# The expert stage written out tile by tile, with 71 tiles in place of 72

### What is the reference?

```python
def _L0_ffn_ref(x, router_w, w_gate, w_up, w_down):
    xt = x.reshape(-1, D)                                # 4096 tokens x 256
    logits = xt @ router_w.T                             # 8 experts
    topk_vals, topk_idx = jax.lax.top_k(logits, TOP_K)   # TOP_K = 2
    g = jax.nn.sigmoid(topk_vals)
    g = g / (g.sum(axis=-1, keepdims=True) + 1e-10)
    out = jnp.zeros_like(xt)
    for e in range(E):
        ge = jnp.sum(jnp.where(topk_idx == e, g, jnp.zeros_like(g)), axis=-1)
        h = jax.nn.silu(xt @ w_gate[e]) * (xt @ w_up[e])
        out = out + ge[:, None] * (h @ w_down[e])
    return out.reshape(B, S, D)

...
x = x + _L0_xcond_ref(_layernorm(x), ctx_1024, ctx_1024, condB_tau[:, None], fside_BxS2_0, ...)
x = x + _L0_ffn_ref(_layernorm(x), router_w, w_gate, w_up, w_down)
```

### What was edited?

The loop is gone and every lap is written out, so that every number of a lap is a constant. On TensorE the place of the weights is loaded into registers once for each tile and kept until its down matmuls; before, a lap loaded it again for the tiles that crossed the lap's edge. The number of tiles goes from 72 to 71, the most that 8192 rows in eight regions can need, and the tables and the last waits follow.

```diff
@@ -37,7 +37,7 @@
 NG, GPI, NR = NB // RB, SPI // G // RB, 22
 RING = 2 * RB
 REG = TOK + P
-NT = 2 * TOK // P + NE
+NT = 2 * TOK // P + NE - 1
 ROWS = NE * REG + NE * P
 PW = D + 2
 SCALE = 0.25
@@ -194,7 +194,7 @@
         te_i = sb("te_i", [1, NT], I32)
         tw_i = sb("tw_i", [1, NT], I32)
         upto_i = sb("upto_i", [1, NE], I32)
-        lap_i = sb("lap_i", [1, NT], I32)
+        lap_i = sb("lap_i", [1, TPI * (NT // TPI + 1)], I32)
         lap_f = sb("lap_f", [1, NT])
         changes = sb("changes", [1, NT])
         others_i = sb("others_i", [1, NT], I32)
@@ -293,13 +293,7 @@
 
         def tile_blocks(eng, step):
 
-            for it in (-1, 0, 1):
-                for loc in range(TPI):
-                    step(it, loc)
-            with eng.Fori(2, NT // TPI - 1) as it:
-                for loc in range(TPI):
-                    step(it, loc)
-            for it in (NT // TPI - 1, NT // TPI):
+            for it in range(-1, NT // TPI + 2):
                 for loc in range(TPI):
                     step(it, loc)
 
@@ -336,7 +330,7 @@
                 sp.wait_ge(weights_in, 32 * (p + 1))
 
             for i in range(TPI):
-                sp.wait_ge(y_out[i], 16 * NT // TPI)
+                sp.wait_ge(y_out[i], 16 * ((NT - 1 - i) // TPI + 1))
 
         def experts_pool(pool):
             def step(it, loc):
@@ -363,7 +357,7 @@
                     else:
 
                         others = pool.value_load(others_i[0:1, bass.ds(it * TPI + t - 1, 1)], min_val=16,
-                                                 max_val=16 * NT // TPI)
+                                                 max_val=16 * (NT // TPI + 1))
                         pool.wait_ge(y_out[(t - 1) % TPI], others)
                     pass_waits(pool)
                     pool.indirect_dma_start(
@@ -455,21 +449,11 @@
                 loaded = pe.value_load(tw_i[0:1, bass.ds(it * TPI + t, 1)], min_val=32, max_val=32 * NE)
                 return w0, loaded
 
-            def column_at(it, t):
-
-                if not inside(it, TPI, t, NT):
-                    return None
-                return pe.value_load(te_i[0:1, bass.ds(it * TPI + t, 1)], min_val=0, max_val=(SLOTS - 1) * 2 * EW),
-
             held = {}
 
             def step(it, loc):
-                if loc == 0:
-                    held[-2] = column_at(it, -2)
-                    if inside(it, TPI, 0, NT):
-                        held[0] = ring_at(it, 0)
-                    else:
-                        held[-1] = column_at(it, -1)
+                if it == 0 and loc == 0:
+                    held[0] = ring_at(it, 0)
 
                 t = loc + 1
                 if inside(it, TPI, t, NT):
@@ -482,7 +466,7 @@
 
                 t = loc
                 if inside(it, TPI, t, NT):
-                    w0, loaded = held[loc]
+                    w0, loaded = held[it * TPI + t]
                     pe.wait_ge(weights_in, loaded)
                     pe.wait_ge(xst_ready, it * TPI + t + 1)
                     if inside(it, TPI, t - 2, NT):
@@ -494,10 +478,8 @@
                                                 W[:, bass.ds(w0 + (b * EW + (2 * k + n) * F), F)],
                                                 start=(k == 0 and i == 0), stop=(k == KC - 1 and i == 2))
                     ins.then_inc(gu_done, 1)
-                    if loc == 0:
-                        held[-1] = column_at(it, -1)
-                    if loc + 1 < TPI:
-                        held[loc + 1] = ring_at(it, t + 1)
+                    if inside(it, TPI, t + 1, NT):
+                        held[it * TPI + t + 1] = ring_at(it, t + 1)
 
                 t = loc - 1
                 if inside(it, TPI, t, NT):
@@ -510,7 +492,7 @@
 
                 t = loc - 2
                 if inside(it, TPI, t, NT):
-                    w0 = held[t][0]
+                    w0 = held[it * TPI + t][0]
                     pe.wait_ge(ht_ready, it * TPI + t + 1)
                     if inside(it, TPI, t - 1, NT):
                         pe.wait_ge(y_ready, it * TPI + t)
@@ -689,7 +671,7 @@
             const(pool.memset(V[:, :, :, :, :], 0.0))
             pool.wait_ge(pool_const, 14)
             const(pool.memset(V[:, :, :, :, E:E + 1], 1.0))
-            const(pool.iota(lap_i[:, :], [[16, NT // TPI], [0, TPI]], base=0, channel_multiplier=0))
+            const(pool.iota(lap_i[:, :], [[16, NT // TPI + 1], [0, TPI]], base=0, channel_multiplier=0))
 
             def step(it, loc):
                 ul, s, j, w = loc // 8, loc % 8, loc % G, loc % 16
@@ -1019,7 +1001,7 @@
             dve.tensor_scalar(te_i[:, :], place[:, :], float(2 * EW), None, ALU.mult).then_inc(table_step, 1)
 
             dve.wait_ge(pool_const, 16)
-            dve.tensor_copy(lap_f[:, :], lap_i[:, :]).then_inc(table_step, 1)
+            dve.tensor_copy(lap_f[:, :], lap_i[:, 0:NT]).then_inc(table_step, 1)
             dve.tensor_tensor(changes[:, 0:NT - 1], te_f[:, 1:NT], te_f[:, 0:NT - 1], ALU.is_gt).then_inc(table_step, 1)
             dve.wait_ge(table_step, TABLE - 1)
             dve.scalar_tensor_tensor(out=others_i[:, 0:NT - 1], in0=changes[:, 0:NT - 1], scalar=16.0,
```

### What did one profiled run look like?

One profiled execution on the slowest core, in us unless ns is written; L12 is line 12 of the kernel. 1 busy time (PEld: TensorE's weight loads), 2 busy tenths in 40 slices (PEclk: granted clock), 3 DMA queues, 4 the chain that ended last, 5 costly groups with the idle time before them and its releaser, 6 DMA issues.

```text
span 759.5 us, 20699 instructions
## 1 busy us (share of the span) xinstructions
PE 685.1 (90%) x6795; PEld 594.0 (78%) x6796; DVE 403.9 (53%) x962; ACT 333.7 (44%) x648; POOL 349.8 (46%) x533
## 2 busy tenths in 40 slices
PE   4699999999999999986159999999999999999994
PEld 3588888888888888875048888888888888888884
DVE  5366677677677676755514444444344443444442
ACT  2367676767676767664023232332223322233230
POOL 3235357757576767565601334333332433333333
PEclk8899999999999999998569999999999999999998
DMA  5223527181927263531866364643636363233220
GB/s 148 53 103 154 183 112 268 63 320 51 325 67 275 90 243 108 197 139 42 192 223 215 54 191 82 166 108 52 211 55 212 56 211 55 50 53 52 46 34 9
DMA packets 54284, 100.02 MB, mean 132 GB/s; under 512 B 7352, under 2 KB 44480, under 8 KB 50624
## 3 DMA queue, kind: packets, MB, share of 16 engines
q1 hardware_dynamic: 29824, 72.10, 27.0%
q0 software_dynamic: 13440, 16.86, 12.9%
q10 hardware_dynamic: 10944, 10.04, 5.1%
HBM read 53.79 MB, written 46.24 MB: 132 GB/s over the span
## 4 chain that ended last, share of the span: by engine, by line
PE 82%; ACT 5%; issue 5%; DVE 3%; POOL 2%; DMA 1%; ACTq 1%; POOLq 0%; SPq 0%; DVEq 0%
PE PS L493 27%; PE PS L519 13%; PE PS L1248 5%; PE PS L1188 5%; PE PS L508 4%; PE PS L1222 4%; PE PS L1194 3%; PE PS L1255 3%; PE PS L1207 3%; PE PS L1241 2%; PE PS L480 2%; PE PS L1266 2%; DVE W L906 1%; PE PS L1331 1%; PE PS L1298 1%
## 5 line engine op out<-in xcount | busy, mean ns | idle before, releaser
L369 POOL DMA_INDIRECT out_dram<-V,META x72 | 111.6, 1550 | 239.5 <-issue 121.9
L493 PE MATMUL PS<-W,XST_high 128*128 x576 | 188.4, 408 | 0.0
L427 DVE TENSOR_TENSOR w_raw<-PS,w_raw 128x512 f32<-128x512 f32 x72 | 49.9, 693 | 188.5 <-ACT w_raw L402 185.5
L493 PEld LDWEIGHTS PS<-W,XST_high 128*128 128x128 f32 x576 | 104.2, 191 | 20.2
L402 ACT ACTIVATE w_raw<-PS 128x512 f32<-128x512 f32 x72 | 43.0, 597 | 175.0 <-PE PS L493 175.0
L493 PE MATMUL PS<-W,XST_low 128*128 x288 | 114.4, 397 | 0.0
L519 PE MATMUL PS<-W,HST_high 128*128 x576 | 111.4, 291 | 0.8 <-DVE V L442 0.8
L1065 ACT ACTIVATE AT<-PS,delta_col 128x1024 f32<-128x1024 f32 x64 | 71.4, 1115 | 55.6 <-PE PS L1207 55.6
L519 PEld LDWEIGHTS PS<-W,HST_high 128*128 128x128 f32 x576 | 88.1, 189 | 1.1 <-issue 1.0
L854 DVE TENSOR_REDUCE NM<-PS 128x8 f32<-128x1024 f32 x64 | 78.1, 1221 | 13.4 <-PE PS L1200 11.1
L519 PE MATMUL PS<-W,HST_low 128*128 x288 | 81.2, 282 | 0.0
(11 more groups left out here) (168 smaller groups left out, 1284.5 us busy)
## 6 DMA issues: line engine op xcount, KB each, us to landing
split_weights<-W SPq DMA_DIRECT2D x14, 1536.0 KB, 7.3
W<-split_weights SPq DMA_DIRECT2D x14, 1536.0 KB, 8.6
XP<-routed_rows ACTq DMA_DIRECT2D x72, 129.0 KB, 2.4
X<-in_x_dram SPq DMA_DIRECT2D x16, 256.0 KB, 2.8
CTX<-in_ctx_dram SPq DMA_DIRECT2D x16, 256.0 KB, 3.1
w_raw<-in_L_ffn_w_gate_dram SPq DMA_DIRECT2D x8, 512.0 KB
w_raw<-in_L_ffn_w_up_dram SPq DMA_DIRECT2D x8, 512.0 KB
w_raw<-in_L_ffn_w_down_dram SPq DMA_DIRECT2D x8, 512.0 KB
```

The costliest lines, as they stand in the source:

```text
L369: pool.indirect_dma_start(out_by_token, bass.IndirectOffsetOnAxis(ap=META[:, t % TPI, 1:2].bitcast(U32), axis=0), YS[:, t % TPI, :], None, ...
L427: dve.tensor_tensor(HS[:, t % 2, :], bank(2 * (t % 2) + 1), SG[:, t % 2, :], ALU.mult).then_inc(h_ready, 1)
L493: ins = pe.matmul(bank(2 * (t % 2) + n), XST[a][:, t % 2, k * P:(k + 1) * P], W[:, bass.ds(w0 + (b * EW + (2 * k + n) * F), F)], start=(k ...
```

### What were the times without the change?

| | before |
|---|---|
| median of 3 runs, us | 769.04 (765.43 to 769.54) |
| profiled execution, us | 761.27 |
| its span, us | 759.5 |
| mean granted clock of TensorE | 0.966 |
| TensorE matmul busy, us | 685.1 (90%) |

### What did the forecast say?

The prediction took TensorE to bound the expert stage; 4.9 us for the tile plus 7.2 us for six loop edges made 12.1 us, so 769.04 became 756.9 us, likeliest 756.5, range 750 to 762.

### Faster or slower?

The edit saved 1.5% of the run time.

| | before | after |
|---|---|---|
| median, us | 768.46 (765.43 to 769.54, 6 runs) | 754.57 (750.81 to 758.73, 6 runs) |
| ratio to before | | 0.9849 (95% interval 0.9813 to 0.9885) |
| profiled execution, us | 761.27 | 757.59 |
| its span, us | 759.5 | 755.9 |
| TensorE matmul busy, us | 685.1 | 685.6 |

The kernel is faster by 1.5%. By the medians that is 13.9 us, by the ratio 11.6 us (8.8 to 14.4). The two profiled spans, however, differ by only 3.6 us. Both can be true, because the profiled executions differ in the attention stage as well, which the change does not touch. So the expert stage is compared by itself here. The ratios given leave out one execution of 876.57 us (laps written out, 72 tiles) and one of 2263 us (before), which were far slower than all others of the same kernel.

The account below looks back on a forecast made before the run.

Parts of the forecast that it names:

- TensorE bounds the stage, the other engines' loads and waits cost nothing: Expert stage: TensorE is on the path for almost every piece; VectorE, ScalarE and GpSimd table loads and register waits cost nothing.
- Six edges of the loop at 1.2 us each, 7.2 us in all: TensorE at the expert loop's passes: idle issue time twice and slower first matmuls, 1.2 us per edge, 7.2 us saved.
- Unrolled tiles show no such gap at a lap boundary: Expert stage's unlooped part: no gap at lap boundaries; a tile starts 4.87 us after the one before (417.11 to 421.98).
- The fill and drain stay as they are, so the tile is worth 4.9 us: Expert pipeline: dropping one tile of 72 leaves its fill and drain unchanged and saves 4.9 us.
- Straight code that stalls on its fetches: Instruction queues fetching 71 straight tiles: about 35 stalls of 2 us cost 70 us, near 830 us; slower by over 0.5%: 0.05.
- The sum: Whole kernel: 4.9 us for the tile plus 7.2 us for the edges, 12.1 us off 769.04, giving 756.9 us.

### Why was the prediction right, and which of its steps were off?

**The outcome.** Forecast were 756.5 us with a range of 750 to 762; measured were 754.57. The main cause is shown: TensorE sets the pace of the expert stage (from the second tile's transposes to the end of the span), and the kernel before lost 7.3 us there at the boundaries of eight-tile laps and 4.87 us on a 72nd tile. With the laps written out alone (old register loads, 72 tiles) the kernel took 0.9899 of before (0.9861 to 0.9937) and the stage was 6.6 us shorter; with the tile alone dropped it took 0.9960 (0.9928 to 0.9993) and the stage was 3.1 us shorter. The whole change made the stage 12.06 us shorter.

**TensorE bounds the stage, the other engines' loads and waits cost nothing.** Right for the loop. With the loop kept on ScalarE, VectorE and GpSimd and TensorE's laps written out (71 tiles), the stage took 360.2 us; the other way round 366.5 us, with all six of TensorE's gaps at lap boundaries. It does not hold at the very end, where GpSimd's adds count (below).

**Six edges of the loop at 1.2 us each, 7.2 us in all.** Right in size: the stage before spent 7.34 us over steady tiles of 4.873 us, the stage after -0.29. The prediction put this down to "the edges of the loop" and looked no further, and that reading was too narrow. A body of two laps, which runs three times in place of six, kept 7.07 us; and only five of the six edges follow a branch back, while the first, at the loop's entry, has none and still cost 1.03 us. What the trace shows at a boundary is a queue of work on TensorE's sequencer: a branch (0.21 us), then three register loads of 0.30 us, each with 0.15 us of register arithmetic and its checks, about 2.5 us together, against matmuls in hand for about 2.4. Writing the laps out alone took 6.2 of the 7.3 us, although the three loads stayed, so it is the loads together with the waits and places worked out from the loop's register that made the gap; how the two share it was not tried apart. The 1.15 us that were left stood at the same boundaries (up to 5.54 us from tile to tile). With the registers loaded once for each tile no boundary was longer than its neighbours, with 71 tiles or with 72; but in the one run with 72 every tile took 0.5% longer, for a reason that stays open.

**Unrolled tiles show no such gap at a lap boundary.** The piece that it names, 417.11 to 421.98 us, lies inside a lap. The one boundary between written-out laps in the kernel before begins 4.87 us later, and it takes 4.93 us, so the step holds there:

```profile
426.85 0.22 PE PS L480 x2
...
431.78 0.22 PE PS L480 x2
```

It does not hold in every program: with the old register loads such boundaries took up to 5.54 us with 72 tiles, and 5.37 us at the same place as above when the loop was kept with 71.

**The fill and drain stay as they are, so the tile is worth 4.9 us.** This step missed by 0.6 us. TensorE is done 4.87 us sooner, but the tail, from VectorE's last rows to the end of the span, grew from 8.71 to 9.31 us; it was 9.15 to 9.31 in all four kernels that ran with 71 tiles and 8.34 to 8.71 in the four with 72. The end of GpSimd's adds into the output, first before, then after (start, length, engine, line, operation, output<-inputs, count, idle before and what ended it):

```profile
747.78 1.54 POOL L369 DMA_INDIRECT out_dram<-V,META  x1 [3.12 <-issue]
750.24 1.54 POOL L369 DMA_INDIRECT out_dram<-V,META  x1 [0.92 <-issue]
753.03 1.54 POOL L369 DMA_INDIRECT out_dram<-V,META  x1 [1.25 <-DMA out_dram<-V,META]
```

```profile
743.58 1.54 POOL L363 DMA_INDIRECT out_dram<-V,META  x1 [3.10 <-DMA out_dram<-V,META]
747.56 1.54 POOL L363 DMA_INDIRECT out_dram<-V,META  x1 [2.44 <-DVE V L436]
749.40 1.54 POOL L363 DMA_INDIRECT out_dram<-V,META  x1 [0.30 <-issue]
```

The last two adds are 2.79 us apart before and 1.84 after. VectorE gave the last rows at 750.79 and 746.59, so the last add started 2.24 us behind them before and 2.81 after; from there to the end are 6.5 us in both. The trace shows what held them. Where the expert changes, and at the first tile past all rows, the kernel lets an add wait until the add before it has landed, and the chain of waits after the change goes through such a landing:

```profile
743.58 3.13 DMA out_dram<-V,META
746.71 0.02 issue
```

The rows of the 70th tile were begun at 744.13 us, and its add started at 747.56, 0.85 us behind this landing and 3.43 us behind its rows, where the six adds ahead of it came 1.91 us behind theirs; the line above names VectorE as the end of that idle time, but its rows had long been there. The last add then followed 1.84 us later, right behind it in GpSimd's own stream. All four kernels with 71 tiles have these two steps (3.33 to 3.43 us, and 1.84 us); none of the four with 72 has them. There the 70th tile is the third last and its rows come 4.65 us after those of the 69th, so the landing is over in time; with 71 it is the second last, and at the end, where TensorE has less to do between two tiles, its rows come after 2.45 us. Against the other three kernels with 72 tiles, with tails of 8.34 to 8.41 us, this costs 0.9 us; in the kernel before, the last add was 0.33 us late for a reason that stays open. The tiles behind the 69th hold no rows for these inputs: the queue of the adds moved 0.00 MB for the last three before and the last two after, and 0.13 MB for a full tile.

**Straight code that stalls on its fetches** was the way to a slower kernel, near 830 us. It did not happen: in the DMA queues on the page of the profile the instruction packets rose from 48 to 61 and from 28 to 36, and no issue gap is left on TensorE.

```profile
q8 instruction: 61, 1.00, 0.5%
q14 instruction: 36, 0.29, 0.1%
```

**The sum.** The forecast's 4.9 us for the tile and 7.2 us for the edges gave 12.1 us; the trace gives 4.87 for the tile, 7.63 for the boundaries (7.34 and 0.29) and 0.15 in the first tiles, less 0.60 in the tail, which is 12.05 and, within rounding, the stage's 12.06. That the tail's loss was made up by boundaries worth a little more than booked is luck. The medians differ by 13.9 us, the ratio says 11.6 (8.8 to 14.4), so the 12.06 us of the stage are enough to explain the result, and the rest is within its uncertainty.

### What carries over to other kernels?

A matmul engine that is 99% busy (306 of the 310 us from 430 to 740 before) can still lose time to its own sequencer. Count the register loads and branches that follow each other between two groups of matmuls and compare their sum with the matmuls already handed over: two loads (about 1.4 us) were free here, three in a loop cost 0.8 to 1.5 us a lap, and three in written-out laps 0.1 us on average and 0.7 at most. Load each register once, a tile ahead, and spread the loads. Do not put a loop's cost down to its branch: a longer body kept 7.07 of 7.34 us. Before a tile is dropped at the end, look at what still has to land behind it, and at which wait moves into the last tiles.

### What did the runs show of the hardware?

**TensorE's clock rose at a different time in each execution, and that moves the whole kernel by several us.** The first matmuls of the attention stage, which is the same code in all kernels, as the timeline of TensorE shows them, before and then after (start, length of 12 matmuls):

```profile
21.82 2.93 PE L1248 MATMUL PS<-W 128*128 128x256 f32 x12 [1.41 <-DVE W L906]
26.50 1.70 PE L1248 MATMUL PS<-W 128*128 128x256 f32 x12 [1.75 <-DVE QB L895]
36.31 1.69 PE L1248 MATMUL PS<-W 128*128 128x256 f32 x12
```

```profile
22.50 2.93 PE L1230 MATMUL PS<-W 128*128 128x256 f32 x12 [1.41 <-DVE W L888]
27.19 2.93 PE L1230 MATMUL PS<-W 128*128 128x256 f32 x12 [1.75 <-DVE QB L877]
42.88 2.93 PE L1230 MATMUL PS<-W 128*128 128x256 f32 x12
48.43 1.70 PE L1230 MATMUL PS<-W 128*128 128x256 f32 x12
```

2.93 us are the lower level (1.2 GHz), 1.70 the upper (2.4 GHz). In this execution before, the engine was at the upper level from 26.5 us on at the latest; in the one after only from some time between 43 and 48 us. Nearly the whole delay arises there: the second of ScalarE's 64 wide passes of the attention (L1065 before, L1047 after) began at 39.79 before and at 48.09 after, 8.3 us later, and the last still 8.0 us later. The expert stage began 8.46 us later (397.09 against 388.63), and this is why two profiled spans differ by 3.6 us where the stage differs by 12.06. The other six profiles lie between (391.0 to 396.3); the one whose 12 matmuls already took 1.70 us at 26 us began its expert stage at 391.0, the others at 394.1 to 396.3. One of these, the kernel with two laps in its body, kept the loop on every engine, so a late rise does not need the laps written out.

The clock row of the page reads 9 in the first slices of after, though its matmuls still took 2.93 us at 42.88 us; this trace holds no clock event before 57 us, and the row shows full speed there. The Trainium skill, page "TensorE: Matmul & The Clock Gate", section "Seeing it yourself", warns that the recorded clock events are not to be trusted one by one. This trace agrees; the durations of equal matmuls are the safer reading.

**A register load takes TensorE's sequencer about 0.30 us** (295 to 682 ns over the kernels), with 0.15 us of register arithmetic behind it, and a taken branch 0.21 to 0.24 us. None of it shows as busy time of an engine; it shows as "issue" once the queued matmuls have run out.
